# Where sweeps, transposes and the last outputs stand in a fused cross-attention kernel: extra sweeps inside blocks, one transpose a phase, a last phase begun by TensorE

## The diff under test

Sweeps are now placed by a plan. Phase 0 has four extra sweeps (between projections and between products with v) and phase 1 has one, where phase 0 had one after each of its four runs before; the sweep ahead of the first scores is dropped. At most one tile is transposed in a block: one in the first block of phases 1 to 5 and one at the end of the second block of phase 1, in the bank `single`. k of phase 1, and q and half of k of phase 2, are projected into the bank `heads`. In phase 15 PE begins the scores itself with a product of ones and a masked row of maxima; ACT copies no seed there, and no seed is loaded. The denominators of phase 14 are taken in the first block of phase 15, its reciprocals follow, and its output projection moves from behind the last products with v to ahead of the last two chunks. `wo` and `o_part` have two buffers. The first batch's scaling and shift move: DVE does one operation a tile, and POOL two over all four tiles (128 x 1024 elements each) near the end. The diff, cut to its core:

```diff
+BEGUN = (0, 1) + tuple(range(KT * LAST, KT * PHASES))
-def sweeps_of(run):
-    sweeps = [FIRST + 3 * run + i for i in range(3)] if run < EXTRA else [2 * run + FIRST + EXTRA + i for i in range(2)]
-    return [s for s in sweeps if s < SWEEPS * PHASES]
+def turned_in(n, block):
+    if block == 0:
+        return {1: 0, 2: 2, 3: 3, 4: 4, 5: 5}.get(n)
+    return 1 if n == 1 and block == 1 else None
+def extra_sweeps(n):
+    return {0: (2, 1, 1), 1: (0, 1, 0)}.get(n, (0, 0, 0))
...
-    order += [(("q", 1), (2,)), (("max", 0), (0,)), (("k", 1, 0), (1,))]
+    order += [(("q", 1), (2,)), (("max", 0), (0,)), (("k", 1, 0), HEADS)]
...
@@ gpsimd, after the last adds @@
             normalise(LAST - 1)
+            split_wo(LAST - 1)
             heads_lo(LAST - 1)
-            eng.wait_ge(aux_done, USE["out", LAST - 2, 1] + 1)
-            split_wo(LAST - 1)
-            eng.wait_ge(aux_done, USE["out", LAST - 1, 1] + 1)
+            gain_and_shift()
             split_wo(LAST)
@@ tensor @@
             def begin_scores(c):
...
+                if c >= 2:
+                    eng.wait_ge(exp_done, c - 1)
                 for head in range(2):
                     rows = slice(head * DH, (head + 1) * DH)
-                    nc.tensor.matmul(st_bank(c, head), ones_r[rows, :],
+                    nc.tensor.matmul(st_bank(c % 2, head), ones_r[rows, :],
...
-                if c < 2:
+                if c in BEGUN:
                     begin_scores(c)
                 else:
-                    eng.wait_ge(seeded, c - 1)
+                    eng.wait_ge(seeded, seeds_before(c))
...
+            def half_values(n, r):
+                first = KT * n + (r // 2) * 4
+                times_v(first)
+                times_v(first + 1)
+                for s in SWEEP_PLAN[n, "extra", r]:
+                    sweep(s)
+                times_v(first + 2)
+                times_v(first + 3)
             for n in range(PHASES):
                 run(n, 0)
                 if n == 0:
                     project_k(1, 1)
-                if prepares(n):
+                    sweep(SWEEP_PLAN[0, "extra", 0][0])
+                    project_q(2)
+                    project_k(2, 0)
+                    sweep(SWEEP_PLAN[0, "extra", 0][1])
+                    project_k(2, 1)
+                elif prepares(n):
                     project_q(n + 2)
+                    if turned_in(n, 0) is not None:
+                        turn(1, turned_in(n, 0))
                     project_k(n + 2, 0)
-                if turns_second(n):
-                    turn(1, 2 * (n - 1))
-                if prepares(n):
                     project_k(n + 2, 1)
-                for s in sweeps_of(RUNS * n)[2:]:
-                    sweep(s)
+                if n == LAST:
+                    denominators(n - 1)
                 run(n, 1)
-                for kt in range(4):
-                    times_v(KT * n + kt)
-                if n:
+                half_values(n, 1)
+                if 0 < n < LAST:
                     denominators(n - 1)
-                for s in sweeps_of(RUNS * n + 1)[2:]:
-                    sweep(s)
                 run(n, 2)
                 if values_of(n):
                     project_v(values_of(n), 2 * (n % 2))
-                if turns_second(n):
-                    turn(1, 2 * (n - 1) + 1)
-                if values_of(n):
                     project_v(values_of(n), 2 * (n % 2) + 1)
+                if turned_in(n, 1) is not None:
+                    turn(1, turned_in(n, 1))
                 if n >= 2:
                     project_out(n - 2, 0)
                     project_out(n - 2, 1)
-                for s in sweeps_of(RUNS * n + 2)[2:]:
-                    sweep(s)
+                if n == LAST - 1:
+                    max_rows(LAST)
+                if n == LAST:
+                    project_out(n - 1, 0)
+                    project_out(n - 1, 1)
                 run(n, 3)
-                for kt in range(4, KT):
-                    times_v(KT * n + kt)
-                for s in sweeps_of(RUNS * n + 3)[2:]:
-                    sweep(s)
-            project_out(LAST - 1, 0)
-            project_out(LAST - 1, 1)
+                half_values(n, 3)
             denominators(LAST)
```

More of the change, by code:

```diff
@@ L30, with seeds_before @@
 LAST = PHASES - 1
+BEGUN = (0, 1) + tuple(range(KT * LAST, KT * PHASES))
+def seeds_before(c):
+    return sum(i not in BEGUN for i in range(c + 1))
 def prepares(n):
@@ L40, in values_of, with sweep_plan @@
     return n // 2 + 1 if n // 2 + 1 < GROUPS else None
-def turns_second(n):
-    return 1 <= n <= TURNS // 2
-def sweeps_of(run):
-    sweeps = [FIRST + 3 * run + i for i in range(3)] if run < EXTRA else [2 * run + FIRST + EXTRA + i for i in range(2)]
-    return [s for s in sweeps if s < SWEEPS * PHASES]
+def turned_in(n, block):
[4 more added lines that the diff above has]
+    return {0: (2, 1, 1), 1: (0, 1, 0)}.get(n, (0, 0, 0))
+def sweep_plan():
+    plan, at = {}, FIRST
+    for n in range(PHASES):
+        between = dict(zip((0, 1, 3), extra_sweeps(n)))
+        for r in range(RUNS):
+            first = 1 if n == 0 and r == 0 else 0
+            for name, count in ((("left", r), 1 - first), (("right", r), 1), (("extra", r), between.get(r, 0))):
+                plan[(n, *name)] = [i for i in range(at, at + count) if i < SWEEPS * PHASES]
+                at += count
+    return plan
+SWEEP_PLAN = sweep_plan()
 def uses_in_order():
@@ L59, in uses_in_order, with swept @@
     order += [(("v", 0, j), (j % 2,)) for j in range(QT)]
-    order += [(("q", 1), (2,)), (("max", 0), (0,)), (("k", 1, 0), (1,))]
+    order += [(("q", 1), (2,)), (("max", 0), (0,)), (("k", 1, 0), HEADS)]
     for n in range(PHASES):
-        runs = [sweeps_of(RUNS * n + r) for r in range(RUNS)]
-        pairs = [[(("sweep", s), PAIR) for s in sweeps] for sweeps in runs]
-        order += pairs[0][:2]
+        def swept(place, r, n=n):
+            return [(("sweep", s), PAIR) for s in SWEEP_PLAN[n, place, r]]
+        order += swept("left", 0) + swept("right", 0)
@@ L65, in uses_in_order @@
         if n == 0:
-            order += [(("k", 1, 1), SINGLE)]
-        if prepares(n):
-            order += [(("q", n + 2), (0,) if n == 0 else SINGLE), (("k", n + 2, 0), (1,) if n == 0 else (0,))]
-        if turns_second(n):
-            order += [(("turn", 1, 2 * (n - 1)), (1,))]
-        if prepares(n):
-            order += [(("k", n + 2, 1), SINGLE)]
-        order += pairs[0][2:] + pairs[1][:2]
-        if n:
+            extra = swept("extra", 0)
+            order += [(("k", 1, 1), SINGLE), extra[0], (("q", 2), HEADS), (("k", 2, 0), SINGLE), extra[1],
+                      (("k", 2, 1), HEADS)]
+        elif prepares(n):
+            order += [(("q", n + 2), SINGLE)]
+            if turned_in(n, 0) is not None:
+                order += [(("turn", 1, turned_in(n, 0)), (1,))]
+            order += [(("k", n + 2, 0), (0,)), (("k", n + 2, 1), SINGLE)]
@@ L75, in uses_in_order @@
+        if n == LAST:
             order += [(("den", n - 1), SINGLE)]
-        order += pairs[1][2:] + pairs[2][:2]
+        order += swept("left", 1) + swept("right", 1) + swept("extra", 1)
+        if 0 < n < LAST:
+            order += [(("den", n - 1), SINGLE)]
+        order += swept("left", 2) + swept("right", 2)
         if values_of(n):
-            order += [(("v", values_of(n), 2 * (n % 2)), SINGLE)]
-        if turns_second(n):
-            order += [(("turn", 1, 2 * (n - 1) + 1), (0,))]
@@ L81, in uses_in_order @@
-        if values_of(n):
-            order += [(("v", values_of(n), 2 * (n % 2) + 1), (1,))]
+            order += [(("v", values_of(n), 2 * (n % 2)), SINGLE), (("v", values_of(n), 2 * (n % 2) + 1), (1,))]
+        if turned_in(n, 1) is not None:
+            order += [(("turn", 1, turned_in(n, 1)), SINGLE)]
         if n >= 2:
             order += [(("out", n - 2, 0), (0,)), (("out", n - 2, 1), SINGLE)]
-        order += pairs[2][2:] + pairs[3]
-    order += [(("out", LAST - 1, 0), (0,)), (("out", LAST - 1, 1), (1,)), (("den", LAST), SINGLE)]
+        if n == LAST - 1:
+            order += [(("max", LAST), (1,))]
@@ L87, in uses_in_order @@
+        if n == LAST:
+            order += [(("out", n - 1, 0), (1,)), (("out", n - 1, 1), (0,))]
+        order += swept("left", 3) + swept("right", 3) + swept("extra", 3)
+    order += [(("den", LAST), SINGLE)]
     return order + [(("out", LAST, t), (t % 2,)) for t in range(QT)]
@@ L127, in build @@
         wo_raw = sb("wo_raw", [P, D])
-        wo = [sb(f"wo_{part}", [P, D], F32R) for part in ("hi", "lo")]
+        wo = [[sb(f"wo{s}_{part}", [P, D], F32R) for part in ("hi", "lo")] for s in range(2)]
         fcb_row, g_row, b_row = (sb(s, [P, D]) for s in ("fcb_row", "g_row", "b_row"))
@@ L145, in build @@
         o_norm = sb("o_norm", [P, LQ])
-        o_part = [sb(f"o_{part}", [P, LQ], F32R) for part in ("hi", "lo")]
```

(116 more changed lines are left out.)

55 lines of the change are left out of this document (29 added, 26 removed).

## The computation

```python
# x: (2, 512, 256)   ctx: (2, 1024, 256)   16 heads of width 64
qh = (x @ W_qs).reshape(B, 512, 16, 64)
kh = (ctx @ W_ks).reshape(B, 1024, 16, 64)
vh = (ctx @ W_vs).reshape(B, 1024, 16, 64)
attn = softmax(einsum('bqhd,bkhd->bhqk', qh, kh) / 8.0)
out = einsum('bhqk,bkhd->bqhd', attn, vh).reshape(B, 512, 1024) @ fc_w + fc_b
y = out + x
return (y - mean(y)) * rsqrt(var(y) + 1e-5) * ln_g + ln_b
```

## Where the time went without the edit

| | before |
|---|---|
| median of 3 runs | 486.47 us |
| profiled execution: its time / its span | 486.86 us / 485.0 us |
| PE busy | 440.0 us (91%) |
| POOL busy | 365.7 us (75%) |
| ACT busy | 320.9 us (66%) |
| DVE busy | 306.0 us (63%) |
| PE busy in 30 to 142 us, 200 to 300 us, 430 to 485 us | 101.9 of 112, 99.5 of 100, 33.9 of 55 us |
| mean granted PE clock in 430 to 445, 445 to 455, 465 to 475, 475 to 485 us | 0.91, 0.79, 0.73, 0.50 |

### Profiler output for the unedited kernel

The page is one execution under the profiler, slowest core; times in us unless marked ns, Lnnn a source line. Parts: engine busy times, 40 slices in busy tenths (PEclk is TensorE's granted clock), DMA queues, the critical chain, the costliest instruction groups (busy, mean ns, idle before and its releaser), DMA issues.

```text
span 485.0 us, 6776 instructions
## 1 busy us (share of the span) xinstructions
PE 440.0 (91%) x2517; PEld 263.2 (54%) x2517; DVE 306.0 (63%) x363; ACT 320.9 (66%) x397; POOL 365.7 (75%) x250
## 2 busy tenths in 40 slices
PE   5987889999999999999999999999999999896943
PEld 4663555555565655556565656565565556343422
DVE  2865546657556576657575665666877767663557
ACT  3245656775867777776878676776777776767610
POOL 4526556889779988898789878998889868894154
PEclk9999899999999999999999999999999999897985
DMA  6530202002030110202030202101030101010011
GB/s 216 174 88 0 68 0 91 1 1 77 1 100 0 40 39 14 87 1 79 1 100 0 79 0 59 43 14 65 0 100 3 55 0 57 1 55 0 12 54 44
DMA packets 19648, 22.06 MB, mean 45 GB/s; under 512 B 3488, under 2 KB 16672, under 8 KB 19616
## 3 DMA queue, kind: packets, MB, share of 16 engines
q1 hardware_dynamic: 19328, 20.58, 13.7%
q10 hardware_dynamic: 288, 1.05, 0.7%
HBM read 20.32 MB, written 1.31 MB: 45 GB/s over the span
## 4 chain that ended last, share of the span: by engine, by line
PE 67%; DVE 11%; POOL 9%; ACT 6%; issue 4%; DMA 1%; POOLq 0%; SPq 0%; DVEq 0%; ACTq 0%
PE heads L549 18%; PE st L536 15%; PE pair L504 10%; PE single L460 8%; POOL ksum L349 6%; PE single L484 5%; PE pair L484 4%; DVE piece L818 3%; PE pair L460 3%; PE pair L580 3%; PE single L558 2%; DVE y L880 2%; POOL o_norm L355 2%; ACT st L716 2%; ACT probs L706 1%
## 5 line engine op out<-in xcount | busy, mean ns | idle before, releaser
L349 POOL TENSOR_TENSOR ksum<-ksum,probs 128x1024 f32<-128x1024 f32 x90 | 214.2, 2380 | 58.2 <-ACT probs L706 51.0
L818 DVE TENSOR_REDUCE piece<-pair 128x2 f32<-128x1024 f32 x120 | 147.0, 1225 | 102.1 <-PE pair L504 102.1
L706 ACT ACTIVATE probs<-st 128x1024 f32<-128x1024 f32 x128 | 124.6, 1023 | 78.4 <-PE st L536 77.1
L716 ACT ACTIVATE st<-seed 128x1024 f32<-128x1024 f32 x126 | 126.6, 1030 | 0.7 <-DMA seed<-maxima 0.7
L549 PE MATMUL heads<-probs,v 128*64 128x512 f32 x512 | 120.0, 612 | 0.0
L504 PE MATMUL pair<-k_hi,q_hi 64*128 64x512 f32 x240 | 60.1, 497 | 13.6 <-DVE piece L818 8.7
L549 PEld LDWEIGHTS heads<-probs,v 128*64 128x64 f32 x512 | 34.7, 140 | 66.4 <-issue 60.8
L504 PEld LDWEIGHTS pair<-k_hi,q_hi 64*128 64x128 f32 x240 | 22.8, 185 | 66.9 <-DVE piece L818 28.5
L536 PE MATMUL st<-q_hi,k_hi 64*128 64x512 f32 x256 | 52.6, 404 | 6.3 <-ACT st L716 6.3
L851 DVE RECIPROCAL den<-den 128x128 f32<-128x128 f32 x60 | 52.7, 919 | 1.2 <-ACT den L691 1.2
L536 PE MATMUL st<-q_lo,k_hi 64*128 64x512 f32 x256 | 51.9, 398 | 0.0
(11 more groups left out here) (132 smaller groups left out, 654.8 us busy)
## 6 DMA issues: line engine op xcount, KB each, us to landing
seed<-maxima SPq DMA_DIRECT2D x16, 512.0 KB, 4.0
wqk_raw<-in_L_xattn_W_qs SPq DMA_DIRECT2D x16, 128.0 KB, 3.7
wqk_raw<-in_L_xattn_W_ks SPq DMA_DIRECT2D x16, 128.0 KB, 3.9
wv_raw<-in_L_xattn_W_vs SPq DMA_DIRECT2D x8, 256.0 KB, 4.6
wo_raw<-in_L_xattn_fc_w SPq DMA_DIRECT2D x16, 128.0 KB, 2.0
ctx_raw<-in_ctx SPq DMA_DIRECT2D x3, 512.0 KB, 6.6
y<-in_x ACTq DMA_DIRECT2D x1, 512.0 KB, 3.8
ctx_raw<-in_ctx ACTq DMA_DIRECT2D x1, 512.0 KB, 5.8
```

The lines of the kernel that those rows point to most:

```text
L349: eng.tensor_tensor(ksum[n % 2][:, :, :], left[:, :, :], probs[c % 4][:, :, :], ALU.add).then_inc(ksum_done, 1)
L706: nc.scalar.activation(probs[c % 4][:, :, :], st[c % 2][:, :].rearrange("p (h q) -> p h q", h=2), ACT.Exp).then_inc(exp_done, 1)
L716: nc.scalar.activation(st[c % 2][:, :].rearrange("p (h q) -> p h q", h=2), seed[n % 2][:, :, :], ACT.Copy).then_inc(seeded, 1)
L818: nc.vector.tensor_reduce(piece[n % 2][:, half, :, qt], sweep_banks(s)[:, :].rearrange("p (h k) -> p h k", h=2), AX.X, ALU.max, negate=Tru ...
```

## Timing with the edit

The kernel now needs 3.4% less time.

The kernel after takes 471.49 us (median of 4 runs, 468.47 to 472.27), the one before 486.50 us beside it (485.54 to 488.58). The ratio is 0.9663 with a 95% interval of 0.9634 to 0.9692: 15 us faster by the medians, 15 to 18 us by the interval. The profiled execution took 472.27 us, the longest of the four; its span is 470.2 us.

A forecast was written before the change was run, and what follows sets the result against it. PE, busy 99.5 of 100 us in the middle, was taken to bound the kernel. From 486.5 us, 8 us (early) and 9 us (last part, 1 + 7.8) came off: 469.5 us, 8 times in 10 within 464 to 477 us.

The forecast's parts named there:

- The two large terms: 8 us off in the early part, and 7.8 us between the last products with v and the last denominators.
- The early waits: Between 30 and 142 us, PE waits of 10.2 us are touched by the change; 8 us come off.
- An extra sweep stands far enough from its neighbour: First phases: 1.4 to 1.8 us of other work between sweeps, about what DVE needs; some tenths left at each.
- The middle has the same work, and nothing is to be had there: Middle of the kernel: work is the same, so no gain was expected.
- PE begins the last scores itself: Last part: no 3.93 us wait for ACT's seed, but denominators of phase 14 wait for POOL's sums; about 2 us off.
- The last products with v end 1 us earlier relative to now: Last part: phase 14's output, waiting for POOL, gives back part of the seed's gain; about 1 us earlier, at 461.6.
- The moved denominators win 7.8 us: Kernel's end: last denominators begin right behind the last products with v, instead of 7.8 us after them.
- The way to slower: Last part: PE's waits for POOL take back 9 us and 3 more; about 489 us; slower by over 0.2%: chance 0.03.

## Review

### Why the prediction was right, and where a term of it was off

The kernel went from 486.5 to 471.5 us (ratio 0.9663, 0.9634 to 0.9692); 469.5 us was forecast, 464 to 477 us as the range. The main causes are two of like size. PE, which is busy 99.5 of 100 us in the middle, lost 11.6 us in the first phases (30 to 142 us) waiting for DVE and ACT, and now loses 1.9 us: 8.1 us of lead, which it still has at the denominators of phase 10. And the last denominators (phase 15's), which before began 11.4 us after the start of the last products with v, begin 3.5 us after it, since output and weights of phase 14 no longer stand between: 7.9 us.

The forecast added 8 us (early), nothing (middle), 1 us (up to the last products with v) and 7.8 us (behind them). The traces show 8.1, 1.0, -2.8 and 7.9 us, and 0.6 us behind the last denominators: 14.8 us. The two large terms are right in mechanism and size. That the sum lies only 2 us off is in part luck, since the gain in phases 11 to 14, which was put at nothing, stands against the loss ahead of the last products, which was forecast as a gain.

- *The early waits (for DVE's sweeps, transposed pieces and k's remainder) are worth their length and are carried to the end; 8 us.* Right in mechanism and size: the lead is 8.28 us at phase 3 and 8.08 us at phase 10. With the placing of sweeps and transposes alone undone in the kernel after, the 5.4 us of waits for sweeps came back in full, and 479.5 us were measured.
- *An extra sweep stands far enough from its neighbour.* Right: of four stops (5.4 us) one is left, 0.6 us.
- *The middle has the same work, and nothing is to be had there.* This step failed for phases 11 to 14, where PE's waits for sweeps fell from 3.3 to 1.3 us. DVE did two operations of 128 x 256 a tile there, one of which took 2.4 to 2.7 us beside POOL's sums, and PE then waited for the sweep reduction behind them. With the two operations put back in the kernel after, 473.9 us were measured (ratio 0.9771, 0.9719 to 0.9824) and PE waited 5.1 us for sweeps in phases 11 to 14 instead of 1.3 us. It also explains in part why the new places of sweeps and transposes alone, put into the kernel before, brought 6 us and not 8: with PE moved forward the operations fell differently beside POOL's sums, and these stops grew from 3.3 us before to 5.2 us.
- *PE begins the last scores itself, about 2 us less at the seed.* Right where it stands: the scores that waited 3.93 us for the seed began 16.0 us behind the denominators of phase 13 before, and 14.2 us now (443.52 - 427.57; 432.76 - 418.54). At the end that was worth nothing that can be told: with ACT's seeds put back, 471.0 us were measured, the same as with the change. In the traces of the two, PE's stop for POOL ends 2.1 us earlier without the seeds; the rest of the way to the last products with v then takes 5.1 us at a mean clock of 0.67 instead of 3.2 us at 1.00. Whether other executions lose it in the same way no run shows.
- *The last products with v end 1 us earlier relative to now.* This is the term that was mis-sized, and its sign was wrong. Their lead over before is 6.3 us, not 9 us: measured from the denominators of phase 13, 2.8 us are given back, where a gain of 1 us was forecast. I had named the stop ahead of phase 14's output, but took POOL's operations at the durations of the rows of before. In phase 15 DVE adds the chunks, and POOL's operations beside those sums took 1.39 for 0.40, 1.59 for 0.73, 2.27 for 1.26 and 1.31 for 0.40 us: 3.8 us more, and PE waits 3.88 us. With four of these sums made 16 instead of 512 columns wide (which leaves the other columns out of the denominators), POOL's times fell to 0.40, 0.73, 1.29 and 0.40 us, PE's wait to 1.5 us and the kernel to 465.7 us. The trace of before had a sign of it, late in phase 15, where POOL's normalisation took 2.05 us beside DVE's sums:

```profile
460.44 3.36 DVE L868 TENSOR_TENSOR ksum<-ksum,probs 128x1024 f32<-128x1024 f32 x2
460.67 2.05 POOL L355 TENSOR_TENSOR o_norm<-o_raw,den 128x512 f32<-128x512 f32 x1 [8.20 <-DVE den L851]
```

- *The moved denominators win 7.8 us.* Right in mechanism and size, 7.9 us. The kernel before with the new places of sweeps and transposes alone is the clean comparison: its last products begin at 451.72, those of the full change at 451.71; its last denominators begin at 463.13, those of the full change at 455.19.
- *The way to slower, that PE waits in order for POOL at the moved outputs and POOL's two added operations take the gain back,* happened in part, through the contention and not through the two added operations, which stand behind the stop (446.43 to 451.27 us). Moving phase 14's output behind the last products with v, with POOL's work unchanged, took the stop away and 466.4 us were measured.

The Trainium skill, GPSIMD Engine Reference, section Specifications, says that POOL shares its SBUF interfaces with VectorE, with contention when a DVE instruction has two SBUF inputs or runs in a 2-port performance mode. The traces agree: beside DVE's sums, which have two SBUF inputs, the four operations took 3.8 us more. DVE's own scaling of 128 x 256, which has one such input, took 0.38 us in the gap between two sums of POOL and 2.50 us beside one; in which mode DVE ran it no trace shows.

### What to carry to other kernels

A tight engine's small waits near the start are worth their length at the end as long as it stays the tight one; two dependent steps of another engine back to back cost a wait each, and one piece of unrelated work between them pays for it. When work is moved ahead of the tight engine's next step, cost the chain that feeds it with the durations that it has beside its new neighbours, not with those of the old trace: here each of four operations of POOL took 0.9 to 1.0 us more beside DVE's sums, whether its own time was 0.40 or 1.26 us. In the tail, look at what merely stands in program order between the last large products and the chain that ends the kernel; here that was half of the gain.

### What the hardware showed beyond that

The contention of POOL and DVE looks like one waiting out the other's operation, not like both slowing down. In the kernel after (timeline, columns as above), DVE's scaling in phase 11 began at 337.51, just behind the start of the second of two sums of POOL (337.49), and ended at 340.01, just behind its end (334.97 + 4.88 = 339.85). A phase later the same operation took 0.38 us; it began at 364.17, in the gap between POOL's two sums (364.15 to 364.30). Of the four such operations the other two did the same, one of either kind (2.50 and 0.40 us):

```profile
334.97 4.88 POOL L382 TENSOR_TENSOR ksum<-ksum,probs 128x1024 f32<-128x1024 f32 x2 [1.74 <-ACT probs L762]
...
337.51 2.50 DVE L959 TENSOR_SCALAR y<-y,meanvar,rstd 128x256 f32<-128x256 f32 x1
...
361.77 5.02 POOL L382 TENSOR_TENSOR ksum<-ksum,probs 128x1024 f32<-128x1024 f32 x2
...
364.17 0.38 DVE L959 TENSOR_SCALAR y<-y,meanvar,rstd 128x256 f32<-128x256 f32 x1
```

So a few tenths of a us in the start of a small operation can decide over 2 us of it. That one waits out the other was not tried by itself. DVE's reductions of sweeps, which read PSUM, show none of this: the 120 of each kernel took 1.18 to 1.23 us, with POOL busy 75% and 79% of the span.

The granted clock did not answer alike to the same idle time. At the start of phase 14 PE stands idle 1.32 and about 1 us both in the kernel after and in the one that has the late part of the change alone (sweeps and transposes as before); behind it the views by stretch (stretch, its length, busy us and instructions of PE, PEld, DVE, ACT and POOL, granted clock, DMA share, GB/s) say of the kernel after

```profile
410.40:418.50 8.10, 8.10 (x30) 3.70 (x32) 2.38 (x5) 5.34 (x6) 5.76 (x4) 0.62 0.00 0
```

and of the late part alone, with the idle time inside the stretch,

```profile
414.00:424.00 10.00, 7.68 (x46) 3.33 (x44) 5.95 (x7) 8.77 (x10) 8.26 (x7) 1.00 0.00 0
```

In the first, PE ran mostly at the lower of its two levels (1.2 of 2.4 GHz), and the way from phase 10's denominators to phase 13's took 80.3 us; in the second it stayed at the upper level, and the same way took 77.7 us. What decides it was not tried. It can be one reason for the spread of single runs (468.5 to 472.3 us), and it is a reason not to read one trace's last 2 us as an effect of a change.
